# A fused attention and expert layer on eight cores: fills moved in time, second head's rows sent directly, four heads' bias stored together

**Trace summary.** The page is one execution under the profiler, slowest core; times in us unless marked ns, Lnnn a source line. Parts: engine busy times, 40 slices in busy tenths (PEclk is TensorE's granted clock), DMA queues, the critical chain, the costliest instruction groups (busy, mean ns, idle before and its releaser), DMA issues.

```text
span 204.4 us, 4839 instructions; the slowest of 8 cores (197.1 to 204.4 us)
## 1 busy us (share of the span) xinstructions
PE 177.5 (87%) x1710; PEld 100.0 (49%) x1710; DVE 176.8 (86%) x458; ACT 144.2 (71%) x212; POOL 129.4 (63%) x141
## 2 busy tenths in 40 slices
PE   4824990798689899999999999999999999988993
PEld 4701370476467454455546545554544443433563
DVE  6999469986769999998998999899999999989823
ACT  4792264032122499997988899798989999999931
POOL 8085018149221997967797698869879979782000
PEclk9996698569889999999999999999999999999999
DMA  6993118314944016515043241505245230000001
GB/s 174 230 285 131 30 28 291 95 42 155 273 151 155 5 31 156 166 40 170 18 170 109 80 152 50 171 19 170 52 135 165 87 123 5 0 0 3 5 0 51
DMA packets 7719, 21.33 MB, mean 104 GB/s; under 512 B 1195, under 2 KB 3247, under 8 KB 7567
## 3 DMA queue, kind: packets, MB, share of 16 engines
q1 hardware_dynamic: 7151, 20.71, 33.0%
q10 hardware_dynamic: 544, 0.31, 0.8%
HBM read 19.17 MB, written 1.64 MB: 102 GB/s over the span
## 4 chain that ended last, share of the span: by engine, by line
PE 42%; POOL 12%; DVE 12%; issue 11%; DMA 9%; ACT 7%; SPq 5%; ACTq 0%; POOLq 0%; DVEq 0%
POOL z L561 11%; PE ps L682 9%; PE ps L667 8%; PE ps L645 6%; DMA bias_rel<-bias_h 5%; DVE xn L789 5%; PE ps L257 5%; ACT st L1011 3%; DMA bias<-bias_rel 3%; ACT pT L1018 3%; PE ps L202 2%; DVE biased_s L878 2%; PE ps L204 2%; PE ps L203 2%; PE ps L585 2%
## 5 line engine op out<-in xcount | busy, mean ns | idle before, releaser
L561 POOL TENSOR_TENSOR z<-st,bias 128x512 f32<-128x512 f32 x70 | 88.6, 1286 | 19.0 <-ACT st L1011 18.9
L878 DVE CUSTOM_DVE_ANT_0 biased_s<-ps,bias 128x512 f32<-128x512 f32 x128 | 82.9, 687 | 8.6 <-PE ps L645 5.1
L1018 ACT ACTIVATE pT<-z 128x1024 f32<-128x1024 f32 x64 | 67.4, 1063 | 0.6
L645 PE MATMUL ps<-ks,qs 72*128 72x512 bf16 x128 | 41.6, 394 | 10.3 <-DMA ks<-parts_k 5.2
L1011 ACT COPY st<-ps 128x512 f32<-128x512 f32 x70 | 39.7, 589 | 12.8 <-PE ps L667 11.8
L682 PE MATMUL ps<-pT,vu 128*32 128x128 f32 x1024 | 41.0, 279 | 1.1 <-ACT oT L998 1.1
L895 DVE TENSOR_TENSOR z<-ps,bias 128x512 f32<-128x512 f32 x58 | 38.7, 687 | 1.7 <-PE ps L667 1.7
L667 PE MATMUL ps<-qs,ks 98*128 98x512 bf16 x128 | 38.9, 384 | 1.1 <-DVE z L895 0.9
L682 PEld LDWEIGHTS ps<-pT,vu 128*32 128x32 f32 x1024 | 24.3, 109 | 23.3 <-issue 19.0
L230 ACT ACTIVATE th<-ps 128x512 f32<-128x512 f32 x16 | 9.5, 594 | 22.2 <-PE ps L204 22.2
L645 PEld LDWEIGHTS ps<-ks,qs 72*128 72x128 bf16 x128 | 11.3, 100 | 26.1 <-DVE negmax L878 12.8
(11 more groups left out here) (110 smaller groups left out, 191.9 us busy)
## 6 DMA issues: line engine op xcount, KB each, us to landing
bias<-bias_rel SPq DMA_DIRECT2D x16, 704.0 KB, 5.7
ks<-k_parts SPq DMA_DIRECT2D x15, 144.0 KB
bias<-w1T SPq DMA_DIRECT2D x4, 512.0 KB, 10.3
qs<-q_parts SPq DMA_DIRECT2D x15, 72.0 KB
w2s<-w2T SPq DMA_DIRECT2D x1, 1024.0 KB, 14.6
k_parts<-parts_k SPq DMA_DIRECT2D x1, 768.0 KB, 4.3
q_parts<-parts_q SPq DMA_DIRECT2D x3, 128.0 KB, 4.1
x_own<-x_q SPq DMA_DIRECT2D x1, 256.0 KB, 3.1
```

Source lines behind the costliest of these rows:

```text
L561: nc.gpsimd.tensor_tensor(z[:, k % Z_BUF, n, :], st[:, at % ST_BUF, :], bias[:, (k // QT) % BIAS_BUF, off:off + Q], ALU.add).then_inc(s_ga, 1)
L645: nc.tensor.matmul(ps[:, n, :], qs[0:KC, h % ROWS, t * P:(t + 1) * P], ks[0:KC, h % ROWS, n * 512:(n + 1) * 512], start=True, stop=True).t ...
L878: nc.vector.tensor_tensor_reduce(biased_s[:, n, :], ps[:, n, :], bias[:, h % BIAS_BUF, off:off + 512], -1.0, HIGHEST, ALU.add, ALU.min, ne ...
L1018: nc.scalar.activation(pT[:, k % PT_BUF, :, :], z[:, k % Z_BUF, :, :], ACT.Exp).then_inc(s_e, 1)
```

**Old kernel.**

- time, median of 3: 206.21 us (204.87 to 206.35)
- profiled execution, its own time: 206.41 us
- its span, slowest core: 204.4 us (the cores: 197.1 to 204.4)
- busy: PE, DVE, ACT, POOL: 87%, 86%, 71%, 63%
- granted TensorE clock, slices 1 to 13 of 40 (tenths): 9 9 9 6 6 9 8 5 6 9 8 8 9
- PE busy in slices 1 to 13 (tenths): 4 8 2 4 9 9 0 7 9 8 6 8 9
- POOL busy in slices 1 to 13 (tenths): 8 0 8 5 0 1 8 1 4 9 2 2 1

**Computes.**

```python
def _attn(x, w_in, w_gate, b_gate, amplitudes, sharpness, offsets):   # D=128, 16 heads of 8
    k, v, q = split(x @ w_in, 3)                                      # into heads
    scores = einsum('bhqd,bhkd->bhqk', q, k) / sqrt(8)
    # bias[h, i - j] = sum over 21 bumps of a * exp(-|s| * (i - j - o)^2)
    scores = scores + bias[None]
    out = einsum('bhqk,bhkd->bhqd', softmax(scores), v)
    a, g = split(merge_heads(out) @ w_gate + b_gate, 2)
    return a * sigmoid(g)

def _ffn(x, w1, w2, router_w):                                        # 8 experts, top 2
    combine = top2_weights(softmax(x @ router_w.T))
    h = einsum('td,eid->tei', x, w1)
    return einsum('tei,ehi,te->th', h[..., 256:] * silu(h[..., :256]), w2, combine)

xn = layernorm(x)                                                     # x: 4 x 1024 x 128
x = x + _attn(xn, ...) + _ffn(xn, ...)
```

**Modification.** GpSimd's fill of `vu` goes to the start of its program. Its fill of `qs` is written as half as many 4-byte elements and waits until the last group of tokens is normalised; the experts' weight remainders from 1 on wait until VectorE's 18 router steps are done. VectorE makes `amp_h` ahead of the first copy of `xT`. Head 1's rows of `qs` and `ks` are loaded straight from the parts in SBUF by six transfers, behind head 0's. The first store of `bias_h` covers heads 0 to 3, so that head 1's bias is loaded ahead of the stores of the parts and of the other heads' bias. TensorE gets 16 more dummy transposes behind the first `up`.

```diff
--- before.py
+++ after.py
@@ -42,6 +42,7 @@
     VC = COL_TILE
     ROWS = 5
     BIAS_BUF = 5
+    DIRECT_BIAS = 4
     YU_BUF = 4
     UNITS = 2 * E
     EARLY_PAIR = [1, 3, 5]
@@ -183,7 +184,7 @@
 
         def rows_count(h):
 
-            return 32 * (h // ROWS + 1) + (32 * (NPART - 1) if h % ROWS == 0 else 0)
+            return 32 * (h // ROWS + 1) + (32 * (NPART - 1) if h % ROWS < 2 else 0)
 
         def load_rows(sp, h):
 
@@ -437,9 +438,13 @@
                         part_n = bias_h[n * HCOL + heads.start:n * HCOL + heads.stop, :]
                         sp.dma_start(dst[:, n, :], part_n).then_inc(done, 16)
 
-                def load_first_q(m):
-                    sp.dma_start(qs[m * RPART:(m + 1) * RPART, 0, :],
-                                 part(0, m)[0:HD].unsqueeze(1).to_broadcast([HD, NPART, Q])).then_inc(s_rl[0], 16)
+                def load_direct_q(h, m):
+                    sp.dma_start(qs[m * RPART:(m + 1) * RPART, h, :],
+                                 part(0, m)[h * HD:(h + 1) * HD].unsqueeze(1).to_broadcast([HD, NPART, Q])).then_inc(s_rl[h], 16)
+
+                def load_direct_k(h, m):
+                    sp.dma_start(ks[m * RPART:(m + 1) * RPART, h, :],
+                                 parts_k[h * HD:(h + 1) * HD, :, :]).then_inc(s_rl[h], 16)
 
                 def store_q(m):
                     sp.dma_start(q_parts.rearrange("h n d t -> n h d t")[m], part(0, m)).then_inc(s_pst, 16)
@@ -455,35 +460,38 @@
                 sp.wait_ge(s_z, ROWS)
                 sp.wait_ge(s_zq, 1)
                 sp.wait_ge(s_p1[0], 1)
-                load_first_q(0)
-                store_q(0)
+                load_direct_q(0, 0)
+                sp.wait_ge(s_p2, 1)
+                load_direct_q(0, 1)
                 sp.wait_ge(s_bc, 1)
-                store_bias(sp, slice(0, 1), s_bs0)
-                sp.wait_ge(s_p2, 1)
-                load_first_q(1)
+                store_bias(sp, slice(0, DIRECT_BIAS), s_bs0)
                 sp.wait_ge(s_p3, 1)
-                load_first_q(2)
+                load_direct_q(0, 2)
                 sp.wait_ge(s_bs0, 16 * RB)
                 load_bias(sp, 0)
                 sp.wait_ge(s_p3, G)
                 for m in range(NPART):
-                    sp.dma_start(ks[m * RPART:(m + 1) * RPART, 0, :], parts_k[0:HD, :, :]).then_inc(s_rl[0], 16)
+                    load_direct_k(0, m)
+                for m in range(NPART):
+                    load_direct_k(1, m)
+                for m in range(NPART):
+                    load_direct_q(1, m)
+                load_bias(sp, 1)
                 sp.dma_start(k_parts.rearrange("h d n t -> (h d) n t"), parts_k[:, :, :]).then_inc(s_pst, 16)
-                store_q(1)
-                store_q(2)
-                store_bias(sp, slice(1, HCOL), s_bst)
+                for m in range(NPART):
+                    store_q(m)
+                store_bias(sp, slice(DIRECT_BIAS, HCOL), s_bst)
 
                 def load_first_bias(h):
                     sp.wait_ge(s_wl, min(E, (h - 1) * BW // (2 * I) + 1))
+                    if h == DIRECT_BIAS:
+                        sp.wait_ge(s_bst, 16 * RB)
                     load_bias(sp, h)
                     if h + 1 < ROWS:
                         load_rows(sp, h + 1)
 
 
                 sp.wait_ge(s_pst, 16 * (NPART + 1))
-                load_rows(sp, 1)
-                sp.wait_ge(s_bst, 16 * RB)
-                load_bias(sp, 1)
                 load_rows(sp, 2)
                 for h in range(2, BIAS_BUF - 1):
                     load_first_bias(h)
@@ -519,23 +527,28 @@
                 pool.wait_ge(s_id, 1)
                 nc.gpsimd.affine_select(out=ident[:, :], in_=ident[:, :], compare_op=ALU.not_equal, fill=1.0,
                                         base=0, pattern=[[-1, P]], channel_multiplier=1).then_inc(s_id, 1)
-                pool.wait_ge(s_id, 2)
-                nc.gpsimd.memset(qs[PAD:MR.start, :, :], 0.0).then_inc(s_zq, 1)
-                pool.wait_ge(s_zq, 1)
+                nc.gpsimd.memset(vu[:, :, :, :], 0.0).then_inc(s_vz, 1)
+                pool.wait_ge(s_vz, 1)
+                nc.gpsimd.memset(vu[:, :, :, HD:HD + 1], 1.0).then_inc(s_vz, 1)
                 nc.gpsimd.iota(prio[:, :], pattern=[[-1, E]], base=E, channel_multiplier=0,
                                allow_small_or_imprecise_dtypes=True).then_inc(s_zp, 1)
+                pool.wait_ge(s_id, 2)
                 nc.gpsimd.tensor_copy(ident_b[:, :], ident[:, :]).then_inc(s_id, 1)
+                nc.gpsimd.memset(one_s[:, :], 1.0).then_inc(s_os, 1)
+                pool.wait_ge(s_os, 1)
+                pool.wait_ge(s_xn, 4 * G)
+                nc.gpsimd.memset(qs[PAD:MR.start, :, :].bitcast(F32), 0.0).then_inc(s_zq, 1)
+                pool.wait_ge(s_zq, 1)
                 pool.wait_ge(s_xc, 1)
                 nc.gpsimd.tensor_copy(xh[:, :], xT[:, 0, :]).then_inc(s_xh, 1)
                 pool.wait_ge(s_xh, 1)
                 nc.gpsimd.tensor_tensor(xl[:, :], xT[:, 0, :], xh[:, :].bitcast(F32), ALU.subtract).then_inc(s_xl, 1)
                 w1_high(pool, nc.gpsimd.tensor_copy, 0)
                 w1_rest(pool, 0)
-                nc.gpsimd.memset(vu[:, :, :, :], 0.0).then_inc(s_vz, 1)
-                pool.wait_ge(s_vz, 1)
-                nc.gpsimd.memset(vu[:, :, :, HD:HD + 1], 1.0).then_inc(s_vz, 1)
-                nc.gpsimd.memset(one_s[:, :], 1.0).then_inc(s_os, 1)
+                pool.wait_ge(s_wl, 1)
                 nc.gpsimd.memset(ones_f[:, :], 1.0).then_inc(s_onef, 1)
+                pool.wait_ge(s_onef, 1)
+                pool.wait_ge(s_dv, 18)
                 for e in range(1, 4):
                     w1_rest(pool, e)
                 pool.wait_ge(s_os, 1)
@@ -588,9 +601,9 @@
                     if c == NC - 1:
                         mm.then_inc(s_bs, 1)
 
-                def warm_up(n):
+                def warm_up(n, bank):
                     for i in range(n):
-                        nc.tensor.transpose(ps[:, B_GATE, 0:P], ident[:, :], ident[:, :])
+                        nc.tensor.transpose(ps[:, bank, 0:P], ident[:, :], ident[:, :])
 
                 def turn_tokens(g):
                     pe.wait_ge(s_xn, 4 * g + 4)
@@ -606,9 +619,9 @@
                                      start=True, stop=True).then_inc(s_pj, 1)
 
                 pe.wait_ge(s_id, 2)
-                warm_up(WARM_UP)
+                warm_up(WARM_UP, B_GATE)
                 turn_tokens(0)
-                warm_up(6)
+                warm_up(6, B_GATE)
                 turn_tokens(1)
                 pe.wait_ge(s_win, 16)
                 project(0)
@@ -632,6 +645,8 @@
                 gate(pe, 0)
                 pe.wait_ge(s_bc, 1)
                 up(pe, 0)
+                pe.wait_ge(s_p3, 2)
+                warm_up(16, B_P[1])
 
                 def scores(k):
                     h, t = divmod(k, QT)
@@ -816,13 +831,13 @@
                 statistics(2)
                 reciprocals(1)
                 normalise_tokens(1)
-                xT_copy(0)
-                reciprocals(2)
-                normalise_tokens(2)
                 dve.wait_ge(s_mk, 16)
                 nc.vector.tensor_tensor(amp_h[:, :, :], mask[:, :, :],
                                         bcols[:, 0, :].unsqueeze(2).to_broadcast([HC, NC, HCOL]),
                                         ALU.mult).then_inc(s_bd, 1)
+                xT_copy(0)
+                reciprocals(2)
+                normalise_tokens(2)
                 xT_copy(1)
                 first_part(dve, nc.vector.tensor_scalar_mul, 0)
                 xT_copy(2)
```

**Effect.** Change in run time: -5.0%.

The changed kernel takes 195.4 to 195.8 us against 206.3 us before (204.9 to 210.5); the ratio is 0.950, with an interval of 0.941 to 0.960. Its executions took 195.35, 195.57, 195.82, 211.01 and 213.0 us.

A forecast was written before the change was run, and what follows sets the result against it. The prediction took two opening waits to bound the kernel: VectorE's last normalising group and head 1's bias. Its terms, 6.0 + 3.2 - 0.5 = 8.7 us, nearly all kept, gave 197.3 us, range 194.0 to 201.0.

The forecast's parts named there:

- The stalled normalising: VectorE's normalising of the last four token tiles: 7.35 us to about 1.1 us, head 0 beginning about 6 us earlier.
- the two terms: Gains summed in the forecast: 6.0 us from the opening's last normalising group, 3.2 us from the wait for head 1's bias.
- What ends the stall: GpSimd's fill of vu and VectorE hold each other up at SBUF; moving the vu and qs fills leaves about 1.1 us.
- The router: VectorE's router steps before head 0: they move earlier too and lose their collisions with the weight remainders; no size given.
- Head 1's bias: VectorE's 3.17 us wait at 52.52 goes, as the bias lands some 5 us before its use: 3.2 us gained.
- No wait for head 2: Head 2's rows and bias, issued near 40 us and wanted near 53, should cause no new wait.
- The larger first store: Cost of about 0.5 us for the larger first bias store and small collisions of the early fill with the first normalising.
- Nearly all kept to the end: Of the 8.7 us sum nearly all stays to the kernel's end, since the steps behind run back to back.
- The extra transposes: TensorE's extra transposes fall into idle time and should neither cost nor hold the clock.

**Why the prediction was right.**

The forecast was 197.3 us in a range of 194.0 to 201.0; the kernel took 195.4 to 195.8 us, from 206.3. The main cause of the 10 us is that VectorE and GpSimd no longer work in SBUF at the same time in the opening, and that head 1's bias no longer comes late; each is needed for the whole. The last normalising group, 7.33 us on the two slowest cores, takes 1.11 us, and head 1's four steps, 14.3 to 18.6 us by core, take 12.0 to 12.3. With GpSimd's program changed and the transfers as before, the kernel took 203.15 us; with the transfers changed and GpSimd as before, 203.5 to 205.4 us. Given either, the other is worth 7 to 10 us of the slowest core. Alone each is worth less: the first took off 3 us and the second 1 to 3 us of 206.3, or 5 us and 3 to 4.5 us of the 208.0 us that the kernel before took when it was timed beside these two. What was left then held up the slowest core.

- **The stalled normalising.** The prediction took VectorE's last group of four normalisations from 7.35 to 1.1 us and head 0's start 6 us forward. On the core it read, the group went to 1.11 us and the first maximum from 37.10 to 29.42 us, 7.7 us. That was mis-sized by 1.7 us. By that core's rows the 7.7 us are 6.2 from the shorter group, less 2.1 since its tokens came later in this execution, 1.5 from there to the router, 4.4 in the router, and less 2.3 for a new wait, for head 0's rows of `ks`. TensorE's clock has part in the 1.5 us: the stall had left it idle for 6.3 us, and it went on at a granted clock of 0.50 from 18 to 21 us, half the full one, with six bump matmuls in 1.93 us instead of 1.06 and the projections in 3.26 instead of 1.99.
- **One core taken for all.** The prediction read the slowest core alone and spoke of the 7.35 us as the kernel's. The long stall struck two cores of eight; six had 2.65 us, and there the first maximum moved by 2.5 to 4.5 us. The time is that of the slowest core, and before the change core 6, with the short stall and head 1's four steps in 18.0 us, was 1.9 us below the slowest. So the stall's 6 us counted in full only because head 1's wait went on every core with it. Adding the two terms on one core gave a good sum, but in part by luck. With the transfers changed alone it struck three cores, again the slowest: 200.7 to 203.6 us against 193.9 to 196.2 on the others.
- **What ends the stall.** The prediction named the fill of `vu` because VectorE went on as it ended, and credited its move to the start together with the wait ahead of the fill of `qs`. That half fails. With the fill put back behind the first expert's weights and the waits kept, the kernel took 195.57 us. With the fill at the start and GpSimd's wait for the normalised tokens taken out, it took 199.7 and 201.05 us, and the four normalisations 3.97 us, to the end of GpSimd's four instructions on `xh`, `xl` and the first expert's weights. What counts is that GpSimd is idle meanwhile. No run separates from these waits the earlier place of `amp_h` or the halved fill of `qs`. The Trainium skill, page "SBUF — State Buffer", section "Who interferes with whom", says of a VectorE instruction in a two-port mode and a GpSimd instruction: "Whoever issues first gets the shared pair for the whole instruction". The traces agree that one side blocks, as the group's 2.65 or 7.33 us instead of 1.11 show; which mode the normalisation ran in, no row here shows. But the longest single normalisation before, 4.87 us from 13.1 us on, lasted through two GpSimd instructions, a 1.27 us subtraction and the 3.51 us fill; the measurement decides, and the blocked side may wait for more than one instruction. The rows of the kernel before, core 1: the normalisations of the last eight tiles with their shortest, median and longest time in ns, and GpSimd's subtraction, which the fill follows at 14.37 us:

```profile
L789 DVE TENSOR_SCALAR xn<-x_keys,mv,rstd x8: 340/488/4873, 8.8 to 13.1; 128x128 f32<-128x128 f32 x8
13.17 1.27 POOL L293 TENSOR_TENSOR w1l<-bias,w1h 128x512 fp32r<-128x512 f32 x1
```

- **The router.** The prediction said that it "loses its collisions" and gave no price; it has one. Before, VectorE's first maximum stood right behind the router on every core. With GpSimd's wait for the router taken out of the changed kernel it does so again, 2 us later, and the time is 198.0 us. The router itself became 4.4 us shorter on core 1, and 2.3 us of that went into the new wait for head 0's rows.
- **Head 1's bias.** Predicted 3.2 us, the wait in VectorE's row. Head 1's four steps went from 16.7 to 12.3 us on core 1, the slowest, 4.4 us, and from 14.3 to 18.6 down to 12.0 to 12.3 on all. The wait also left TensorE idle and at a lower clock, 0.70 granted from 52.5 to 58.2 us, which a sum of waits leaves out. No wait for head 2 took its place, as forecast: its first maximum waits 0.31 us for TensorE's scores on every core, as before the change, and for no transfer. The "31 heads" of the late store were 31 rows of which 15 are heads; the layer has 16.
- **The larger first store.** Set against it were 0.5 us. From the end of the copy of `bias_h` to the issue of head 0's bias it took 2.2 us, and 2.7 before: one transfer of q had moved ahead of it. The early fill met the first normalising group on one core, 1.22 us instead of 1.11. The term came to nothing.
- **"Nearly all kept to the end".** Core 1 was 12.1 us ahead at its first transposed-score addition (68.70 to 56.63 us) and 10.5 us at the end. Head 0's start and head 1 give 7.7 + 4.4 = 12.1; 1.6 us were lost in the last steps, where the granted clock fell (below). So the forecast sum of 8.7 came near the measured 10.5 us with terms that were each too small and a loss that it did not have.
- **The extra transposes** cost nothing and bring nothing that can be measured: 196.14 us (195.3 to 197.5) without them, so a gain of half a microsecond stays open. That they would not hold the clock was half right: without them all eight cores took 1.22 us for head 0's second pair of score matmuls, with them five did.

**What to carry to other kernels.**

Where VectorE's SBUF work lies on the path, make GpSimd wait for it rather than move one GpSimd instruction: other work of GpSimd that then runs through the stretch can take its place, as it did here. Look at the stretch on every core before a duration is taken as the kernel's, since a collision can be long on some and short on others and the longest sets the time. Price a wait by the stage it lies in, with TensorE's clock behind it, and order one queue's transfers by who needs them first.

**What the hardware showed that was not expected.**

- The stall has few lengths. The kernel before had 2.65 us on six cores and 7.33 or 7.34 us on two, with the order of instructions the same. On core 3 GpSimd's subtraction took 1.38 us instead of 1.26 and VectorE got through at 14.38 us, between two GpSimd instructions; on core 1 it did not, and was held to 17.96 us. Why a core falls to one side was not settled.
- Instructions behind a blocked one already show as begun: with the transfers changed alone, the copy of `xT` from PSUM, 0.69 us otherwise, shows 3.92 us on a core with the long stall. A long row is not always the blocked one.
- From the first transposed-score addition to the start of VectorE's last instruction the same program took 133.2, 134.7 or 136.2 us by core. The first two differ in the last steps: core 1 of the changed kernel, 134.7 us, there fell to half the full clock, 1.2 GHz, with TensorE busy throughout the rows shown. Columns of this view: stretch, its length, busy us of PE, PEld, DVE, ACT and POOL, granted clock, DMA share, GB/s.

```profile
180.00:184.00 4.00, 4.00 (x79) 2.34 (x81) 2.48 (x4) 3.38 (x5) 0.00 (x0) 1.00 0.01 2
184.00:187.00 3.00, 3.00 (x28) 1.96 (x21) 0.55 (x2) 0.51 (x2) 0.00 (x0) 0.94 0.02 5
187.00:190.00 3.00, 3.00 (x16) 3.00 (x15) 0.67 (x2) 0.51 (x2) 0.00 (x0) 0.50 0.00 0
```

Core 1 of the kernel before, 133.2 us, kept the full clock to 203 us. Seven of eight cores lost this 1.5 us in the changed kernel's profile, and four lost it or twice as much before. Why the clock falls there stays open.
